# VectorE takes half of the weight sums in the scan stage, ScalarE's other weight passes move, and the second half of the tokens goes first

**Trace summary.** How to read it: one execution, slowest core, us unless ns; L and a number is a source line. 1 busy time by engine, 2 the same in 40 slices (tenths; PEclk the granted TensorE clock), 3 DMA queues, 4 the chain that set the end, 5 groups by cost and what they waited for, 6 DMA issues and landing times.

```text
span 5372.5 us, 66781 instructions; the slowest of 8 cores (5318.3 to 5372.5 us)
## 1 busy us (share of the span) xinstructions
PE 4762.1 (89%) x24284; PEld 2242.3 (42%) x24284; DVE 2110.4 (39%) x2572; ACT 1495.1 (28%) x2232; POOL 640.7 (12%) x670
## 2 busy tenths in 40 slices
PE   2699889889977769999988888798889999999999
PEld 2344444444433335554433333343334444444444
DVE  5356556556654422225545444454441000000000
ACT  1467667667655510001222222100000000000000
POOL 0032332332321210001000000010000000000000
PEclk9899999999998889999999999899999999999999
DMA  6475775765766562337777777777763222222333
GB/s 178 119 171 138 170 169 145 172 158 147 173 161 158 155 211 102 119 114 231 257 255 258 251 260 240 246 255 228 230 213 101 77 79 79 71 79 79 106 107 118
DMA packets 255634, 883.91 MB, mean 165 GB/s; under 512 B 37840, under 2 KB 58832, under 8 KB 222416
## 3 DMA queue, kind: packets, MB, share of 16 engines
q1 hardware_dynamic: 113328, 408.47, 25.0%
q10 hardware_dynamic: 99072, 303.11, 19.4%
q0 software_dynamic: 42912, 168.05, 10.4%
HBM read 747.14 MB, written 174.59 MB: 172 GB/s over the span
## 4 chain that ended last, share of the span: by engine, by line
PE 53%; DMA 29%; ACT 5%; DVE 5%; issue 4%; ACTq 2%; SPq 1%; POOLq 1%; DVEq 0%; POOL 0%
DMA arena<-wd 18%; PE pb L1272 18%; PE pb L1291 14%; PE pb L578 9%; PE pb L1014 8%; DMA arena<-wo 5%; DVE arena L691 3%; DMA out<-arena 2%; DMA arena<-wg 1%; DMA arena<-wu 1%; ACT L869 1%; ACT arena L835 1%; PE pb L604 1%; ACT arena L869 1%; PE pb L608 1%
## 5 line engine op out<-in xcount | busy, mean ns | idle before, releaser
L1272 PE MATMUL pb<-arena 128*128 128x512 bf16 x8192 | 1808.5, 384 | 134.9 <-DVE arena L1216 134.4
L1272 PEld LDWEIGHTS pb<-arena 128*128 128x128 bf16 x8192 | 808.0, 99 | 1134.3 <-issue 195.5
L578 PE MATMUL pb<-arena 128*128 128x512 bf16 x5120 | 1194.6, 390 | 32.2 <-ACT arena L835 25.4
L1291 PE MATMUL pb<-arena 128*128 128x512 bf16 x4096 | 902.5, 383 | 46.3 <-DVE arena L1326 29.9
L578 PEld LDWEIGHTS pb<-arena 128*128 128x128 bf16 x5120 | 514.3, 101 | 666.5 <-issue 111.6
L691 DVE SCALAR_TENSOR_TENSOR arena<-arena,c_convw 128x512 f32<-128x512 bf16 (+2 forms) x576 | 526.9, 915 | 303.0 <-ACT arena L837 260.3
L1308 DVE TENSOR_TENSOR arena<-arena,pb 128x1024 bf16<-128x1024 bf16 x128 | 156.3, 1221 | 1224.3 <-PE pb L1272 818.3
L1291 PEld LDWEIGHTS pb<-arena 128*128 128x128 bf16 x4096 | 402.9, 99 | 545.6 <-issue 73.7
L1364 ACT ACTIVATE arena<-pb,c_scal 128x1024 bf16<-128x1024 f32 x128 | 141.5, 1106 | 1406.2 <-PE pb L1272 868.9
L1014 PE MATMUL pb<-arena 128*128 128x512 bf16 x2048 | 480.9, 382 | 24.8 <-DMA arena<-ynT_s 18.5
L1216 DVE SCALAR_TENSOR_TENSOR arena<-arena,c_scal 128x2048 bf16<-128x2048 f32 x192 | 451.6, 2352 | 20.0
(11 more groups left out here) (110 smaller groups left out, 2933.6 us busy)
## 6 DMA issues: line engine op xcount, KB each, us to landing
tern_s<-arena POOLq DMA_DIRECT2D x192, 512.0 KB, 8.8
arena<-tern_s SPq DMA_DIRECT2D x192, 512.0 KB, 4.2
arena<-wu ACTq DMA_DIRECT2D x128, 512.0 KB, 4.6
arena<-wg ACTq DMA_DIRECT2D x128, 512.0 KB, 4.7
arena<-wu SPq DMA_DIRECT2D x64, 1024.0 KB, 7.8
arena<-wg SPq DMA_DIRECT2D x64, 1024.0 KB, 9.0
arena<-wd ACTq DMA_DIRECT2D x128, 512.0 KB, 7.1
arena<-wd SPq DMA_DIRECT2D x64, 1024.0 KB, 7.2
```

The costliest lines, as they stand in the source:

```text
L578: mm = e.matmul(self.pb[n % 3], w[:, k * 128:(k + 1) * 128], self.xlnT()[:, k, tb * 512:(tb + 1) * 512], start=(k == 0), stop=(k == 15))
L1272: mm = e.matmul(self.pb[b + 2 * part + blk], self.ring(t)[:, k * 128:(k + 1) * 128], self.xT()[:, k, blk * 512:(blk + 1) * 512], start=(k ...
L1291: mm = e.matmul(self.pb[tt], self.h(8 * g8 + es)[:, tt * 128:(tt + 1) * 128], self.ring(2 * m + es // 4)[:, (es % 4) * 512:(es % 4 + 1) * ...
```

**Timings so far.**

| what | before |
|---|---|
| time, median of 3 runs | 5382.03 us (5373.41 to 5858.33) |
| profiled execution: its own time, and its span on the slowest core | 5374.03 us, 5372.5 us |
| spans of the 8 cores | 5318.3 to 5372.5 us |
| TensorE busy | 4762.1 us, 89% of the span |
| VectorE busy | 2110.4 us, 39% |
| ScalarE busy | 1495.1 us, 28% |
| GpSimd busy | 640.7 us, 12% |
| DMA | 883.91 MB, mean 165 GB/s |
| the chain that ended last, by engine | PE 53%, DMA 29%, ACT 5%, DVE 5% |
| the chain, by line, first four | loads of down's weights 18%, PE L1272 (up and gate) 18%, PE L1291 (down) 14%, PE L578 (in_proj) 9% |

**Reference program.**

```python
def ternary_quant(w):
    scale = jnp.mean(jnp.abs(w)) + EPS
    q = jnp.clip(jnp.round(w / scale), -1.0, 1.0) * scale
    return w + jax.lax.stop_gradient(q - w)

yn = norm_w * (yf * jax.lax.rsqrt(var + EPS))        # yf: gated scan output, 4096 wide
attn = yn @ out_proj_w                               # 4096 x 2048

wu, wg, wd = ternary_quant(W_up), ternary_quant(W_gate), ternary_quant(W_down)   # 8192 x 2048 each
hidden = jax.nn.silu(x @ wu.T) * (x @ wg.T)
ffn = hidden @ wd.T

x = x + attn_block(layernorm(x))
x = x + ffn_block(layernorm(x))
```

**Modification.** VectorE sums the second half of the columns of each of the 128 tiles of up and gate, one tile in each scan step, from one buffer of its own that the sync queue fills. ScalarE keeps the first halves, so that it has three jobs in a half block: two sums and one scaling of out_proj, with two buffers. The 128 sums over down move from the feed-forward pass to out_proj, in 40 parts over its first 14 token tiles, with four buffers. Tokens 1024 to 2047 go first through out_proj and wait in HBM, tokens 0 to 1023 go through the second half of out_proj, stay in SBUF and go through the first pass, as before; the layout of the transposed tokens is now by token tile. Unit 0 does its first 512 tokens for up and gate before the last token tile is transposed, and down's scale is computed at unit 4 instead of unit 60.

```diff
                     self.dve_conv(e, 6 * m + 3 * hf)
+                if steps:
+                    self.dve_job(e, steps[0])
                 for q in steps:
                     if q != steps[0]:
                         self.dve_tr(e, q)
...
                 if m < 32:
                     self.dve_conv(e, 6 * m + 3 * hf + 1)
+                if len(steps) == 2:
+                    self.dve_job(e, steps[1])
...
-                job = 5 * (2 * m + hf)
+                job = 3 * (2 * m + hf)
                 if m < 32:
                     self.act_job(e, job)
...
                     self.act_job(e, job + 1)
                     self.act_gate(e, n + 1)
                     self.act_evict(e, v + 1, n + 2)
-                    self.act_job(e, job + 2)
...
                     self.act_silu(e, v + 1)
-                    self.act_job(e, job + 3)
+                    self.act_job(e, job + 2)
                     self.act_gate(e, n + 3)
+                    self.store_wo(e, job + 2)
                     self.act_evict(e, v + 2, n + 4)
-                    self.act_job(e, job + 4)
                 last = steps[-1] if steps and m < 33 else None
...
+        for i in range(2):
+            e.wait_ge(self.s_wow[i], 16 * 32)
...
     def load_job(self, e, i):
-        half = slice(i % 2 * 1024, i % 2 * 1024 + 1024)
-        if i >= 259:
-            e.wait_ge(self.s_wow[i % 3], 16 * len([j for j in range(256, i) if j % 3 == i % 3]))
-        r = (i - 256) // 2 * 128
-        src = self.wo[r:r + 128, half] if i >= 256 else self.wtile(i // 2)[:, half]
-        e.dma_start(out=self.job_buf(i), in_=src).then_inc(self.s_jl[i % 3], 16)
+        n, k = divmod(i, 3)
+        if i > 4 and (i - 2) % 3 == 2:
+            e.wait_ge(self.s_wow[i % 2], 16 * len([w for w in range(2, i - 1, 3) if w % 2 == i % 2]))
+        src = self.wo_half(self.wo, n) if k == 2 else self.wtile(2 * n + k)[:, 0:1024]
+        e.dma_start(out=self.job_buf(i), in_=src).then_inc(self.s_jl[i % 2], 16)
 
...
+        e.wait_ge(self.s_jl[i % 2], 16 * (i // 2 + 1))
+        if k < 2:
             e.activation(self.job_out(i), self.job_buf(i), AF.Abs,
-                         accum_out=self.sums[:, col:col + 1]).then_inc(self.s_job, 1)
+                         accum_out=self.sum_col(2 * n + k, 0)).then_inc(self.s_job, 1)
         else:
-            k = (i - 256) // 2
             e.activation(self.job_out(i), self.job_buf(i), AF.Identity,
-                         scale=self.c["nwcol"][:, k:k + 1]).then_inc(self.s_job, 1)
...
+        if i < 191:
+            if i:
+                e.wait_ge(self.s_job, i)
             self.load_job(e, i + 1)
-        if i == 319:
-            e.wait_ge(self.s_job, 320)
-            self.store_wo(e, 319)
 
     def store_wo(self, e, i):
-        r, half = (i - 256) // 2 * 128, slice(i % 2 * 1024, i % 2 * 1024 + 1024)
-        e.dma_start(out=self.wo_b[r:r + 128, half], in_=self.job_out(i)).then_inc(self.s_wow[i % 3], 16)
+        e.wait_ge(self.s_job, i + 1)
+        e.dma_start(out=self.wo_half(self.wo_b, i // 3), in_=self.job_out(i)
+                    ).then_inc(self.s_wow[i % 2], 16)
+
+    def dve_job(self, e, q):
+        e.wait_ge(self.s_vl, 16 * (q + 1))
+        e.tensor_reduce(self.sum_col(q, 1), self.vf(108, 1024), axis=AX.X, op=ALU.add,
+                        apply_absolute_value=True).then_inc(self.s_vjob, 1)
+
+    def load_dve_job(self, e, q):
+        if q:
+            e.wait_ge(self.s_vjob, q)
+        e.dma_start(out=self.vf(108, 1024), in_=self.wtile(q)[:, 1024:2048]).then_inc(self.s_vl, 16)
...
         for i in range(2):
             self.load_step(e, i)
+        self.load_dve_job(e, 0)
         for q in range(128):
+            if q < 127:
+                self.load_dve_job(e, q + 1)
...
 
...
-        return self.vb(128, 16384).rearrange("p (k c) -> p k c", k=16)
+        return self.vb(128, 16384).rearrange("p (t k c) -> p t k c", t=8, k=16)
 
     def x2_stage(self, tt):
-        return self.vb(196 + 4 * (tt % 2), 2048).rearrange("p (k c) -> p k c", k=16)
+        return self.xT()[:, tt % 2]
 
     def x2_dst(self, tt):
-        if tt < 8:
-            return self.xT()[:, :, tt * 128:(tt + 1) * 128]
-        return self.x2_stage(tt)
+        return self.x2_stage(tt) if tt < 8 else self.xT()[:, tt - 8]
...
+    def tok(self, dram, tt):
+
+        r = (tt + 8) % 16 * 128
+        return dram[r:r + 128, :]
...
-                        in_=self.ynT_s[tt]).then_inc(self.s_yn[tt % 2], 16)
+                        in_=self.ynT_s[(tt + 8) % 16]).then_inc(self.s_yn[tt % 2], 16)
...
         self.quantise(e, 1)
+        self.dve_ln2_evict(e, 15, [self.pb[2].bitcast(BF16)])
+        e.wait_ge(self.s_djob, 128)
+        e.tensor_reduce(st[:, 42:43], self.sums[:, 0:128], axis=AX.X, op=ALU.add
+                        ).then_inc(self.s_red, 1)
...
                 e.wait_ge(self.s_oadd, 4 * tt)
             e.activation(st[:, 38:39], st[:, 37:38], AF.Exp, scale=-0.5).then_inc(self.s_rms, 1)
+            if tt == 0:
+                e.wait_ge(self.s_red, 2)
+                for i in range(4):
+                    self.load_down_job(e, i)
+            elif tt < 14:
+                self.act_down_jobs(e, 3 * tt - 2)
             if tt:
                 self.act_ln2_evict(e, tt - 1, self.pt)
+            if 0 < tt < 14:
+                self.act_down_jobs(e, 3 * tt - 1)
             e.wait_ge(self.s_ost, 5 * tt + 5)
...
                 e.wait_ge(self.s_oxl, tt)
             e.activation(st[:, 34:35], st[:, 35:36], AF.Exp, scale=-0.5).then_inc(self.s_rstd, 1)
+            if tt < 14:
+                self.act_down_jobs(e, 3 * tt)
+        self.act_ln2_evict(e, 15, [None, self.pb[3].bitcast(BF16)])
...
-            if tt >= 9:
+            if 1 <= tt <= 8:
                 self.pool_spill(e, tt - 1)
...
+        e.wait_ge(self.s_oevA, 15)
+        for blk in range(2):
+            if blk:
+                e.wait_ge(self.s_oadd, 64)
+                self.pe_ln2_transpose(e, 15, [self.pb[2].bitcast(BF16), self.pb[3].bitcast(BF16)])
+                e.wait_ge(self.s_oevV, 16)
+                e.wait_ge(self.s_oevA, 16)
+            for part in range(2):
+                self.wait_tiles(e, 0, part)
+                for k in range(16):
+                    mm = e.matmul(self.pb[4 + 2 * part + blk],
+                                  self.ring(part)[:, k * 128:(k + 1) * 128],
+                                  self.xT()[:, 4 * blk:4 * blk + 4, k, :],
+                                  start=(k == 0), stop=(k == 15))
+                if blk and part == 0:
+                    mm.then_inc(self.s_umm, 1)
+        mm.then_inc(self.s_wused, 1)
...
-                if half == 0 and n == 60:
+                if half == 0 and n == 4:
                     e.wait_ge(self.s_red, 3)
                     e.matmul(self.pb[b + 2][:, 0:1], self.c["ones_f"], self.st2[:, 42:43],
                              start=True, stop=True).then_inc(self.s_sum, 1)
...
                             mm = e.matmul(self.pb[b + 2 * part + blk],
                                           self.ring(t)[:, k * 128:(k + 1) * 128],
-                                          self.xT()[:, k, blk * 512:(blk + 1) * 512],
+                                          self.xT()[:, 4 * blk:4 * blk + 4, k, :],
...
-                if half == 0 and n == 0:
-                    self.dve_ln2_evict(e, 15, [self.pb[2].bitcast(BF16)])
-                if half == 0 and n == 59:
-                    e.wait_ge(self.s_djob, 128)
-                    e.tensor_reduce(self.st2[:, 42:43], self.sums[:, 0:128], axis=AX.X, op=ALU.add
-                                    ).then_inc(self.s_red, 1)
...
     def down_buf(self, i):
-        return self.vf(196 + 4 * (i % 2), 1024)
+        return self.vf((152, 156, 196, 200)[i % 4], 1024)
...
+    def act_down_jobs(self, e, part):
+
+        for i in range(128 * part // 40, 128 * (part + 1) // 40):
+            e.wait_ge(self.s_jd[i % 4], 16 * (i // 4 + 1))
+            e.activation(self.down_buf(i).bitcast(BF16)[:, 0:1024], self.down_buf(i), AF.Abs,
+                         accum_out=self.sums[:, i:i + 1]).then_inc(self.s_djob, 1)
+            if i and i + 3 < 128:
+                e.wait_ge(self.s_djob, i)
+                self.load_down_job(e, i + 3)
...
-                if half == 0 and 3 <= n < 59:
-                    for i in range(128 * (n - 3) // 56, 128 * (n - 2) // 56):
-                        self.act_down_job(e, i)
-                if half == 0 and n == 59:
-                    self.act_scales(e, 2, 3, self.pb[self.up_banks(60) + 2])
+                if half == 0 and n == 3:
+                    self.act_scales(e, 2, 3, self.pb[self.up_banks(4) + 2])
```

More of the change, by code:

```diff
@@ L106, in build @@
         self.x1_s = scr("x1_s", (T, DM), F32)
-        self.x2T_s = scr("x2T_s", (128, 16, 1024), BF16)
+        self.x2T_s = scr("x2T_s", (128, 8, 16, 128), BF16)
         self.c_expa = self.vf(145.75, NH)
@@ L189, in declare @@
         self.s_const = s("const_landed")
```

(101 more changed lines are left out.)

**Effect.** The kernel now needs 3.7% less time.

| what | before | after |
|---|---|---|
| executions, us | 5373.41, 5382.03, 5409.78 | 5188.94, 5188.41 |
| ratio of after to before, with its 95% interval | | 0.9629 (0.9549 to 0.971) |
| profiled execution: its own time, its longest span | 5374.03, 5372.5 us | 5188.94, 5187.4 us |
| spans of the 8 cores | 5318.3 to 5372.5 us | 5159.9 to 5187.4 us |

The changed kernel is 3.7% faster, some 200 us (5188.7 in the mean for 5388.4).

The account below looks back on a forecast made before the run. The prediction took the scan's end and the first up and gate pass to be short of data, not of TensorE. Its terms, -70 - 154 + 15 + 25 + 5 = -179 us, gave 5200 us, range 5090 to 5320.

Parts of the forecast that it names:

- Why up and gate were slow: First pass over up and gate: claimed short of data, not of TensorE, at 3.7 matmuls a us and 255 GB/s.
- The first pass's saving, 154 us: First up and gate pass: without down's sums in 56 units, 3584 matmuls take 796 us instead of 950.
- unit 0 in it, for which 5 us more had been set: Start of the first up and gate pass: unit 0's new order was to cost 5 us.
- Out_proj beside 67 MB more, 25 us lost: Out_proj: down's loads raise demand to 280 GB/s over 14 tiles, above the 255 held; 25 us counted as lost.
- The scan, 70 us saved and 15 lost: Scan: spreading out_proj's scalings over it saves 70 us; VectorE's 128 added reductions, mostly in idle time, lose 15.
- What was priced, VectorE's reductions: Scan: 128 reductions on VectorE at an estimated 1.0 to 1.8 us, 130 to 230 us, 15 us of it lost.
- the 55 us that the forecast had promised for the scan: Scan: the net gain forecast for its part of the change, 70 - 15 = 55 us.
- The strongest way to the other side: Scan and out_proj: reductions and loads fully on the chain (180 us), out_proj held to 255 GB/s (42): about 5385 us, not faster.

**Why the prediction was right, and which of its terms were not.**

The prediction said 5200 us, in a range of 5090 to 5320; 5188.7 us was measured. The direction and the stage that pays were right; three of its terms are off, and one of its reasons is wrong. That the sum came within 12 us is in part luck: on core 7 the first pass over up and gate gained 33 us more than was put down for it and out_proj lost 27 us less, while the scan gained 55 us less, and these nearly cancel.

**The main cause of the gain is that the first pass over up and gate no longer stands behind ScalarE's loads of down's halves, which it fetched one at a time.** On core 7 the pass went from 1076.8 to 895.1 us, 181.7 of the 188 us that this core's span lost; in the mean of the eight cores it lost 163 us of 174. With the sums alone put back into the pass, one load under way at a time, the kernel took 5373.65 to 5384.59 us again; with the sums put back and two loads under way it took 5199.27 to 5207.76 us.

**Why up and gate were slow: wrong.** The prediction read 255 GB/s beside 3.7 matmuls a us as a stage short of data. But in that stretch the DMA engines were 0.77 busy, and the chain of waits ran through one load after the other: at the start of each sum the next half was asked for, to land some 7 us later, 2.3 times a unit, 16 to 17 us in all. Silu, VectorE's product and the next ternary tiles came late behind it. With two loads under way the same stage carried 316 GB/s, at a DMA share of 0.96, and TensorE was busy all the time (240 of 240 us). The Trainium skill's DMA: Bandwidth & Descriptors (Specifications) gives about 358 GB/s as the limit of one core's HBM traffic; the 255 lies well below it, and the measured 316 agrees with it as a bound. The Trainium skill's Perfetto Trace Analysis (Roofline) says that where matmul and HBM utilization are both low a kernel is bound by latency and dependencies; here neither was full, with 3.76 matmuls a us of 4.64 and 254 GB/s, but neither was very low, and what decides is the run with two loads under way.

**The first pass's saving, 154 us: too small.** It measured 181.7 us on core 7, with unit 0 in it, for which 5 us more had been set. 4.5 matmuls a us had been taken for the pass, and it ran at 4.64, the rate of the second pass. Of the 90 us that 1807 matmuls lost before in 480 us (at 500 / 2318 = 0.2157 us each they take 390), 71 were idle time (480 less 409 busy), and the other 19 lie in the busy time, beside a granted clock of 0.93 and 0.92, a mean of its levels of 2.4 and 1.2 GHz. After the change TensorE has no gap there and the clock is 1.00.

**Out_proj beside 67 MB more, 25 us lost: there was no loss.** It took 504.6 us on core 7, 506.5 before. The term rested on 255 GB/s as the most that the engines give; between 2000 and 2400 us the slowest core carried 289 GB/s, with four buffers and TensorE busy throughout.

**The scan, 70 us saved and 15 lost: the first was right, the second is the term that was mis-sized.** On core 7, from 1500 to 1900 us, 2057 matmuls start where 1663 did: 394 more, 76 us at the body's 5.2 a us. But from 200 to 1500 us 6375 start where 6748 did: 373 fewer, 71 us. Out_proj's first matmul came only 10 us earlier in the mean of the eight cores (1935 for 1945 us), and putting the old scan back moved it 8 us later. What was priced, VectorE's reductions, was not the cost: they took 1.21 us each, and with all but 64 of their 1024 columns left out the kernel took 5201.01 to 5206.01 us and was not faster, and out_proj began 7 us earlier on cores 4 to 7.

What was not priced is how late ScalarE's own loads now come. The change goes from three buffers, with halves asked for two jobs ahead, to two buffers with one job of lead, and every third load has to wait until a scaled half has been written out of its buffer. When the slabs of the next group arrive, the halves that ScalarE sums land in 12 to 15 us (1000 to 1060 us on core 7, DMA share 0.87), and it stands still with TensorE's decay exponents behind it: TensorE waited 119.5 us for them from 500 to 1500 us on core 7, 69.3 before. The landings there (size, median us):

```profile
arena<-wg ACTq DMA_DIRECT2D x2, 512.0 KB, 11.8
...
arena<-wu ACTq DMA_DIRECT2D x1, 512.0 KB, 14.5
```

With only the wait for the write taken away, TensorE's wait was about halved (60.0 and 64.4 us on cores 1 and 3, for 115.4 and 116.8), and out_proj began 22 us earlier on cores 0 to 3. With the halves again two jobs ahead as well it was 31.0 us on core 7, and out_proj began 46 us earlier than in the change and, on the same chip, 54 us earlier than with the old scan: about the 55 us that the forecast had promised for the scan. That kernel took 5173.08 to 5176.11 us, and the old scan on the same chip 5209.48 to 5221.83; as a share of before on its own chip it is no gain on the change (0.964 and 0.963). Out_proj took 518 to 525 us there on cores 0 to 3, for 504 to 507; on cores 4 to 7, where it did not, the spans are 212 us shorter than before on the same chip (5130 for 5342 in the mean), and with the change they were 174 us shorter (5173 for 5346). The lead alone was not tried, and both of these runs have one slab buffer fewer.

The Trainium skill's DMA: Bandwidth & Descriptors (Anatomy of one DMA — SWDGE (gpsimd) path) says that DMA engines do not wait on semaphores and that such a wait happens on the issuing sequencer before dispatch. The trace agrees, for ScalarE's queue: what waits for a buffer to come free is ScalarE itself, with all its other work, 30.6 us for the writes alone in the 1000 us of that stretch.

**The strongest way to the other side**, the reductions and their loads lying on the scan's chain in full (180 us) and out_proj held to 255 GB/s (42 us), did not happen: cutting the reductions short won next to nothing, VectorE stood idle 7.5 us in all for their loads on core 7, and out_proj carried more than 255 GB/s. **What stays open:** with more lead 207 of the 327 matmuls that the change lost from 200 to 1500 us (means of the eight cores) come back and the others do not, and TensorE waits 69.1 us for the decay rows, on the sync queue that now also carries VectorE's halves; moving those to another queue was not tried.

**What to carry to other kernels.**

Before a stage is called short of bandwidth, look at how many loads are under way: where the chain of waits is one load after the other, with a DMA share well under 1 (0.77 here), a buffer may be what is missing. Here one buffer more gave nearly all of what moving the work gave (5199 to 5208 us against 5189; 0.965 and 0.963 of before). ScalarE, which fetches its own side work, stopped all its other work when a load was late, so the lead of such loads, in us at the busiest moment of the DMA engines, belongs in the sum. When work is moved to an idle engine, count the buffers that the move takes away as well as the busy time that it adds: VectorE's buffer here had been ScalarE's third.

**What the runs showed that was not expected.**

With two loads under way all eight cores held 312 to 317 GB/s each in the same stretch (2720 to 2960 us), with the DMA engines 0.96 busy or more, while TensorE was busy for 239.45 to 240 of the 240 us. On one chip the four cores of a die were granted 0.95 to 0.98 of TensorE's clock in out_proj (2160 to 2260 us), with TensorE busy throughout; on the chip of the changed kernel that stage had 1.00 on all eight cores in the same code.
